# GpSimd forms the difference of the two last products of c1; VectorE adds it in one instruction

### What is the reference?

```python
def _hamilton(a, b):
    a0, a1, a2, a3 = (a[..., 0], a[..., 1], a[..., 2], a[..., 3])
    b0, b1, b2, b3 = (b[..., 0], b[..., 1], b[..., 2], b[..., 3])
    return jnp.stack([a0*b0 - a1*b1 - a2*b2 - a3*b3,
                      a0*b1 + a1*b0 + a2*b3 - a3*b2,      # c1
                      a0*b2 - a1*b3 + a2*b0 + a3*b1,
                      a0*b3 + a1*b2 - a2*b1 + a3*b0], axis=-1)
...
x = x + _attention(_layernorm(x, ln1w, ln1b), aw, ab, pw, pb)
h = _layernorm(x, ln2w, ln2b)
h = jax.nn.gelu(h @ fw + fb, approximate=False) @ mw + mb
return x + h
```

### Which lines change?

GpSimd's step `product_23` gets a third instruction, which waits for the two products and subtracts the second from the first into a new tile `diff23`. VectorE's step `c1_third` is dropped, and `c1_last` adds `diff23` to `ps_c`; it now waits for `c1b_r` and `p23_r`, and the semaphore `c1c_r` is gone. On VectorE, `c1_third` stood between `c1_second` and `c23_second`.

```diff
+        diff23 = sb("diff23", [P, S])
...
-            def c1_third(n):
+            def c1_last(n):
 
                 dve.wait_ge(s["c1b_r"], n.through())
                 dve.wait_ge(s["p23_r"], n.through())
-                tt(ps_c[:, 1], ps_c[:, 1], prod_23[:, 0], ALU.add).then_inc(s["c1c_r"], 1)
-
-            def c1_last(n):
-
-                dve.wait_ge(s["c1c_r"], n.through())
-                tt(ps_c[:, 1], ps_c[:, 1], prod_23[:, 1], ALU.subtract).then_inc(s["c1_made"], 1)
+                tt(ps_c[:, 1], ps_c[:, 1], diff23[:, :], ALU.add).then_inc(s["c1_made"], 1)
...
                 at(4, c1_second)
-                at(4, c1_third)
                 at(4, c23_second)
                 at(4, c1_last)
                 at(3, add_attention)
...
                 tt(prod_23[:, 0], a[:, 2], b[:, 3], ALU.mult)
-                tt(prod_23[:, 1], a[:, 3], b[:, 2], ALU.mult).then_inc(s["p23_r"], 1)
+                tt(prod_23[:, 1], a[:, 3], b[:, 2], ALU.mult).then_inc(s["p23_raw"], 1)
+                pool.wait_ge(s["p23_raw"], n.through())
+                tt(diff23[:, :], prod_23[:, 0], prod_23[:, 1], ALU.subtract).then_inc(s["p23_r"], 1)
```

More of the change, by code:

```diff
@@ L260, in build @@
             "diffed turned rounded fraced cosined par_ln1_r par_qkv_r par_ln2_r par_fc_r wqkv_sb xhat_sb "
-            "placed p00_r p11_r sq23_raw sq23_r p20_r p23_r c1c_r crossa_r crossb_r crossed c23a_r c0a_r c1a_r c1b_r c23b_r "
+            "placed p00_r p11_r sq23_raw p23_raw sq23_r p20_r p23_r  crossa_r crossb_r crossed c23a_r c0a_r c1a_r c1b_r c23b_r "
             "c0_made c1_made c23_made tripled spec_ps filter_sb attn_ps x_mid mlp_ps x_ready resulted"
```

### What does the profiler show before the change?

How to read it: one execution, slowest core, us unless ns; L and a number is a source line. 1 busy time by engine, 2 the same in 40 slices (tenths; PEclk the granted TensorE clock), 3 DMA queues, 4 the chain that set the end, 5 groups by cost and what they waited for, 6 DMA issues and landing times. The chain is left out here.

```text
span 467.7 us, 6563 instructions
## 1 busy us (share of the span) xinstructions
PE 359.3 (77%) x1436; PEld 197.2 (42%) x1436; DVE 403.6 (86%) x1252; ACT 370.1 (79%) x610; POOL 340.8 (73%) x305
## 2 busy tenths in 40 slices
PE   0475585989969698978799696968688788966775
PEld 0232142463726254443546262534435263625354
DVE  6935968999899989898799999998799999999752
ACT  1487879898888989888889889888889898872531
POOL 3839498869787878788597978787697969795010
PEclk9987787897999998999979999999999998999999
DMA  4273202020202030110202040201102040200001
GB/s 127 69 193 107 69 0 69 0 67 3 67 0 69 1 76 17 37 31 1 69 0 68 0 90 1 67 0 41 29 0 68 0 90 1 67 0 1 22 24 45
DMA packets 10848, 19.71 MB, mean 42 GB/s; under 512 B 1816, under 2 KB 7101, under 8 KB 10819
## 3 DMA queue, kind: packets, MB, share of 16 engines
q1 hardware_dynamic: 10818, 19.43, 16.6%
HBM read 4.74 MB, written 1.05 MB: 12 GB/s over the span
## 5 line engine op out<-in xcount | busy, mean ns | idle before, releaser
L463 PE MATMUL ps_rot<-h,w_fc 128*128 128x512 f32 x128 | 72.4, 672 | 34.8 <-ACT h L565 33.1
L496 PEld LDWEIGHTS ps_out<-w_mlp,hidden 128*128 128x128 f32 x512 | 59.7, 192 | 4.7 <-issue 4.3
L496 PE MATMUL ps_out<-w_mlp,hidden 128*128 (+1 forms) x512 | 59.7, 275 | 0.0
L445 PE MATMUL ps_rot<-h,w_qkv 128*128 128x512 f32 x96 | 53.2, 670 | 6.3 <-ACT h L565 5.5
L565 ACT ACTIVATE hidden<-ps_rot,par_fc 128x512 f32<-128x512 f32 x64 | 43.4, 681 | 16.0 <-PE ps_rot L463 15.7
L452 PE MATMUL ps_rot<-h_diff,w_qkv 128*128 128x512 f32 x96 | 50.3, 631 | 5.9 <-ACT quat L565 2.5
L1048 POOL TENSOR_TENSOR var_eps<-meanvar,eps_tile 128x4 f32<-128x4 f32 x36 | 7.4, 206 | 60.2 <-DVE meanvar L769 54.2
L597 ACT ACTIVATE normed<-x_stream,shift,rstd 128x128 f32<-128x128 f32 x112 | 45.9, 487 | 3.8 <-POOL shift L1056 3.8
L463 PEld LDWEIGHTS ps_rot<-h,w_fc 128*128 128x128 f32 x128 | 22.5, 206 | 61.1 <-ACT h L565 36.4
L393 PE MATMUL ps_rot<-const,normed 128*128 128x128 f32 x128 | 20.6, 285 | 34.7 <-ACT normed L597 34.7
L484 PE MATMUL ps_spec<-triple,neg_hartley 128*128 128x512 f32 x96 | 47.3, 631 | 0.0
(11 more groups left out here) (135 smaller groups left out, 936.2 us busy)
## 6 DMA issues: line engine op xcount, KB each, us to landing
quat<-quat SPq DMA_DIRECT2D x16, 720.0 KB
x_in<-in_L_attn_x_dram SPq DMA_DIRECT2D x4, 256.0 KB, 5.3
w_fc<-in_L_attn_fc_w_dram SPq DMA_DIRECT2D x4, 256.0 KB, 5.1
x_stream<-x_norm SPq DMA_DIRECT2D x4, 256.0 KB, 5.0
out_dram<-result SPq DMA_DIRECT2D x4, 256.0 KB, 2.3
w_qkv_raw<-in_L_attn_attn_w_dram SPq DMA_DIRECT2D x1, 768.0 KB, 4.9
quat<-quat SPq DMA_DIRECT2D x16, 48.0 KB
const<-shape_constants_dram SPq DMA_DIRECT2D x1, 400.0 KB, 4.8
```

The source lines that it names most:

```text
L445: pe.matmul(bank(name, n), w_qkv[:, j], h1[:, :], start=True, stop=True).then_inc(s[name + "_ps"], 1)
L463: pe.matmul(bank(name, n), w_fc[:, k * P:(k + 1) * P], h2[:, :], start=True, stop=True).then_inc(s[name + "_ps"], 1)
L496: last = pe.matmul(ps_out[:, i * E:(i + 1) * E], lhs(k, i), w, start=False, stop=(k == len(pieces) - 1), skip_group_check=True)
```

### What were the times without the change?

| what | value |
|---|---|
| time, median of 3 runs | 466.83 us (466.55 to 468.0) |
| profiled execution: its own time / its span | 469.51 us / 467.7 us |
| granted TensorE clock, mean over the span | 0.949 |
| PE busy | 359.3 us (77%) |
| VectorE busy | 403.6 us (86%) |
| ScalarE busy | 370.1 us (79%) |
| GpSimd busy | 340.8 us (73%) |
| DMA, mean rate | 42 GB/s |

### What did the forecast say?

It took a loop through VectorE, ScalarE and TensorE to bound the 25.15 us slot. Of 16 x 0.70 = 11.2 us removed VectorE work, perhaps 0 to 1 us would show: from 466.8 to 466.3 us, range 461.5 to 469.5.

### Did it help?

Change in run time: +1.4%.

The changed kernel is slower: 473.17 us in the median (472.33 to 476.36), against 467.41 us (466.55 to 469.02) for the kernel before in the same comparison. The ratio is 1.0136, with a 95% interval of 1.009 to 1.0181.

What follows compares the result with a forecast made beforehand.

Steps and rivals of the forecast that it cites:

- the removed add pays nothing: VectorE's L891, 0.70 us, lies where VectorE has time left; the projection wait grows from about 0.67 to 1.4 us.
- the slot is closed by a loop: Steady slot of 25.15 us: 13.6 us on VectorE to the triple product's end, 11.5 us on ScalarE and TensorE.
- VectorE's removed work as a bound: Alternative: VectorE's work alone sets the slot, so 16 x 0.70 = 11.2 us goes, 466.8 to 455.6 us.
- the subtraction fits into the steady slot: GpSimd's added 1.28 us subtraction shrinks its wait for the statistics from 2.5 to about 1.1 us each.
- what it makes after the products comes later by 1.3 us, and I see slack of more than that before each reader: GpSimd's later results: 1.3 us delay, claimed to be covered by slack before each reader.
- The stated way to slower: GpSimd subtraction stretched beside VectorE delays second normalisation and squares about 0.5 us a slot, 8 us, 475 us; slower: 0.15.

### Why was the prediction right about the slot and wrong about the time?

The prediction said 466.3 us, no change, in a range of 461.5 to 469.5 us; measured were 473.17 us, 1.36% slower.

**Right: the removed add pays nothing.** The prediction held that the slot is closed by a loop (VectorE up to the triple product, then ScalarE and TensorE up to the projection), and that the add lies where VectorE waits for the projection anyway. The slot stayed at 25.15 us, and the wait before the attention add went from 0.67 to 1.40 us, forecast at 1.4. With the add gone and no subtraction in its place, the kernel took 467.5 us against 467.58. VectorE's removed work as a bound, which would have given 455.6 us, did not happen.

**Right: the subtraction fits into the steady slot.** It took 1.27 us, forecast 1.28, and GpSimd's wait for the statistics shrank from 2.5 to 1.3 us, forecast 1.1. With the subtraction in all 16 turns and a pause of GpSimd in the start, the kernel took 467.02 us.

**Wrong: "what it makes after the products comes later by 1.3 us, and I see slack of more than that before each reader".** That was looked up in one steady slot and taken for all turns. In the start something else hangs on GpSimd's time, and it is no reader of the products: the batch norm of the branch beside the layers. GpSimd makes its reciprocal deviation, and from that VectorE makes its scale and shift. Before the change GpSimd then idled 0.39 us until `h`, the input of its next instruction, was ready, and VectorE's scale and the instruction after it, 0.15 us each, went through in that time. Counted from GpSimd's first product of the first turn, `h` was ready after 10.49 us before the change and after 10.94 us with it, and the reciprocal deviation ended after 10.17 and 11.52 us: the subtraction and its wait put it 1.35 us back. So GpSimd found `h` ready and went straight on with four instructions, and VectorE's scale took 5.72 us. ScalarE's gate activation waited 6.41 us behind it and TensorE's product of q, k and v 5.12 us. This one stall is the main cause of the measured 5.8 us: again counted from that first product, which the traced execution after the change reached 1.54 us sooner, the first triple product came 5.82 us later than before the change. A single extra subtraction in the first of 16 turns, with VectorE's list untouched, brought the same 5.72 us and 473.71 us; a pause of 0.63 us of GpSimd at this place, with all subtractions kept, took it away, and the kernel took 467.02 us.

**The stated way to slower had the right pair of engines, the wrong direction and the wrong place.** It had VectorE's work stretch GpSimd's subtraction, so that GpSimd ate its slack in each slot, 0.5 us sixteen times, 475 us. The subtraction was not stretched (1.27 us); it was VectorE that was held. The time came out near 475 us by chance, and none of it slot by slot: the triple products run 4.28 us late from the first on, and 2.80 us at the last. The trace of before had the warning: in the start VectorE's shift, 64x1, took 1.04 us beside GpSimd's difference of h, where its two neighbours of the same size took 0.15 us: it ended with that instruction of GpSimd, 0.01 us after it. The prediction read its slack from steady slots alone.

The Trainium skill, page "SBUF — State Buffer", section "SBUF: two separate sides", says that a VectorE operation with two SBUF inputs and a GpSimd operation that reads SBUF share a port pair that only one of them holds, and that the other fully blocks. The trace agrees: the scale has two SBUF inputs and was held 5.72 us, while the product with an input in PSUM ran in 0.68 us beside GpSimd's cross term, at 43.47 us in the kernel before. The same page's summary has the blocked one wait until the first finishes; here the scale waited through four instructions of the other engine, while in the kernel before the shift was let in after one, and what was measured decides.

### What carries over to other kernels?

A pause of an engine can be what another engine lives on. Before work is moved onto GpSimd, look for VectorE instructions beside it that are far longer than their size explains (1.04 us where 0.15 is usual), find out which pause lets the others through, and ask whether the added work closes it, in the start as well as in the steady slots. Where a short VectorE instruction must get through, let GpSimd wait for it: here one wait of 0.63 us was worth 6 us with the stall, and nothing measurable in the kernel before, which has no stall.

### What was not expected of the hardware?

In the two kernels with the stall (the changed one, and the old one with a single extra subtraction) VectorE's scale was not let in at the three places where one of GpSimd's instructions followed another without a pause. It got in when GpSimd waited 0.08 us for its own products (`square` to `sum`). That a pause is always needed is not shown: in the kernel before, VectorE's shift started 0.01 us after GpSimd's `h_diff` (42.50 against 42.49 us) and ended with it, at 43.54 us, although GpSimd's next instruction followed at 43.48 us without a pause. Why the shift was let in there and the scale was held through four instructions is open. VectorE is held beside GpSimd in the steady slot too, before and after the change alike: its `frac`, which reads two SBUF tiles, takes 1.74 us when GpSimd is idle and 3.20 us when GpSimd's `square` has begun before it, and GpSimd's `sum` then takes 2.67 us instead of 1.27. Whether other data placement, an input of the scale in PSUM for instance, would avoid the stall was not tried.
